# Packing the split halves of q and k by way of device memory

### What does this kernel compute?

```python
def _L0_gnn_ref(h, adj, Wq, bq, Wk, bk, Wv, bv, Wo, bo):
    q = split_heads(h @ Wq.T + bq)
    k = split_heads(h @ Wk.T + bk)
    v = split_heads(h @ Wv.T + bv)
    scale = 1.0 / np.sqrt(D_HEAD)
    scores = jnp.einsum('bhqd,bhkd->bhqk', q, k) * scale
    mask = (adj == 0)[None, None, :, :]
    scores = jnp.where(mask, -jnp.inf, scores)
    attn = jax.nn.softmax(scores, axis=-1)
    out = jnp.einsum('bhqk,bhkd->bhqd', attn, v)
    out = out.transpose(0, 2, 1, 3).reshape(b, n, D_MODEL)
    return out @ Wo.T + bo
...
x = _layernorm(x + _L0_gnn_ref(x, adj, ...), axis=-1)
x = _layernorm(x + _L1_gnn_ref(x, adj, L1_gnn_W, L1_gnn_b), axis=-1)
x = _layernorm(x + _L2_gnn_ref(x, adj, L2_gnn_W, L2_gnn_a_src, L2_gnn_a_dst), axis=-1)
x = _layernorm(x + _L3_gnn_ref(x, adj, L3_gnn_W, L3_gnn_b), axis=-1)
```

### What does the change do?

The kernel gets a small array in device memory for each chunk. A chunk's four blocks of `qk16` are stored there with one transfer of 512 KB; the sync queue waits until it has landed and then issues six loads of 128 KB, one for each of the three rows of partitions and the two sides of the operand, each for all four heads. One semaphore for a chunk takes the place of one for a head: the first score of a chunk waits for all six loads. ScalarE's next write of the high halves waits for the store of the graph before, in place of that graph's twelve transfers.

```diff
+        qk_home = [nc.dram_tensor(f"qk_home{c}", [4, P, N], F16, kind="Internal").ap() for c in range(NC)]
...
-        packed = [sem(f"packed{h}") for h in range(H)]
+        packed = [sem(f"packed{c}") for c in range(NC)]
+        qk_left = [sem(f"qk_left{c}") for c in range(NC)]
...
                 blocks = (slice(1, 3), slice(0, 3, 2), slice(1, 4, 2))
-                for g in range(4):
-                    for r in range(3):
-                        sp.dma_start(qkp[DH * r:DH * r + DH, :, 4 * c + g, :],
-                                     qk16[DH * g:DH * g + DH, c, blocks[r], :]).then_inc(packed[4 * c + g], 16)
+                sp.dma_start(qk_home[c].rearrange("k p n -> p k n"), qk16[:, c]).then_inc(qk_left[c], 16)
+                sp.wait_ge(qk_left[c], early(sp, count(16, b + 1)))
+                home = qk_home[c].rearrange("k (g d) n -> d k g n", d=DH)
+                for r in range(3):
+                    for w, k in enumerate(range(4)[blocks[r]]):
+                        sp.dma_start(qkp[DH * r:DH * r + DH, w, 4 * c:4 * c + 4, :],
+                                     home[:, k]).then_inc(packed[c], 16)
...
             def qk_high(b, n):
                 act.wait_ge(qk_ready, count(4, b, n + 1))
                 if n % 2 == 0:
-                    for g in range(4):
-                        act.wait_ge(packed[4 * (n // 2) + g], count(48, b))
+                    act.wait_ge(qk_left[n // 2], count(16, b))
...
             def scores(b, u):
                 t, g, c, _ = unit(u)
                 h = 4 * c + g
-                if u % (UNITS // 2) in range(0, GROUP, 2):
-                    pe.wait_ge(packed[h], count(48, b + 1))
+                if u % (UNITS // 2) == 0:
+                    pe.wait_ge(packed[c], count(96, b + 1))
```

### Where does the old version spend its time?

How to read it: one execution, slowest core, us unless ns; L and a number is a source line. 1 busy time by engine, 2 the same in 40 slices (tenths; PEclk the granted TensorE clock), 3 DMA queues, 4 the chain that set the end, 5 groups by cost and what they waited for, 6 DMA issues and landing times. The chain is left out here.

```text
span 1321.0 us, 32358 instructions
## 1 busy us (share of the span) xinstructions
PE 1213.4 (92%) x10208; PEld 876.6 (66%) x10208; DVE 1120.8 (85%) x2914; ACT 955.2 (72%) x2132; POOL 402.3 (30%) x327
## 2 busy tenths in 40 slices
PE   3878999999999999999999999999999999999765
PEld 1555767767676777767677676767667676767543
DVE  3866989989888998988899898989889898989774
ACT  3887877868686886878688786968878696876221
POOL 2214143240514324151432415142242515122212
PEclk9888999999999999999999999999999999999877
DMA  7111111011111100111110011111101111100000
GB/s 223 45 57 57 25 42 49 20 31 56 40 56 40 54 20 22 56 40 56 40 56 24 24 48 40 56 40 56 39 25 31 40 56 40 40 18 17 1 17 16
DMA packets 56656, 56.34 MB, mean 43 GB/s; under 512 B 7328, under 2 KB 51488, under 8 KB 56608
## 3 DMA queue, kind: packets, MB, share of 16 engines
q1 hardware_dynamic: 56608, 55.74, 14.9%
HBM read 22.15 MB, written 8.39 MB: 23 GB/s over the span
## 5 line engine op out<-in xcount | busy, mean ns | idle before, releaser
L477 ACT ACTIVATE pT<-pt_ps 128x512 f32<-128x512 f32 x512 | 304.7, 595 | 117.3 <-PE pt_ps L932 113.8
L468 ACT ACTIVATE p<-z,nmax 128x512 f32<-128x512 f32 x512 | 369.2, 721 | 10.6 <-DVE nmax L671 9.0
L671 DVE CUSTOM_DVE_ANT_0 z<-s_ps,mask 128x512 f32<-128x512 f32 x512 | 342.1, 681 | 14.3 <-issue 9.2
L932 PE MATMUL pt_ps<-ident,p 128*128 128x128 f32 x2048 | 312.4, 275 | 2.2 <-ACT pT L477 2.1
L932 PEld LDWEIGHTS pt_ps<-ident,p 128*128 128x128 f32 x2048 | 257.7, 143 | 54.6 <-issue 5.6
L925 PE MATMUL s_ps<-qkp 96*128 96x512 f16 x512 | 198.1, 387 | 25.7 <-DVE nmax L671 23.8
L947 PE MATMUL o_ps<-pT,v 128*32 128x256 f32 x2048 | 134.6, 386 | 2.8 <-ACT pT L477 2.8
L426 POOL TENSOR_SCALAR ve<-mv 128x4 f32<-128x4 f32 x64 | 12.4, 193 | 339.3 <-DVE mv L721 339.2
L726 DVE TENSOR_SCALAR res<-res,mv,rstd 128x256 f32<-128x256 f32 x256 | 102.2, 461 | 13.4 <-POOL rstd L430 12.0
L387 POOL TENSOR_TENSOR xt_l<-xt,xt_h 128x1024 f16<-128x1024 f32 x16 | 34.3, 2141 | 244.2 <-ACT xt_h L483 244.2
L405 POOL TENSOR_TENSOR qk<-qk 128x512 f16<-128x512 f32 x64 | 74.9, 1171 | 109.2 <-ACT qk L490 109.2
(11 more groups left out here) (123 smaller groups left out, 2596.8 us busy)
## 6 DMA issues: line engine op xcount, KB each, us to landing
qkp<-qk SPq DMA_DIRECT2D x384, 64.0 KB, 2.0
xt<-xT SPq DMA_DIRECT2D x16, 512.0 KB, 4.2
xr<-x SPq DMA_DIRECT2D x16, 512.0 KB, 3.3
out<-res SPq DMA_DIRECT2D x16, 512.0 KB, 3.2
zm<-adj SPq DMA_DIRECT2D x1, 1024.0 KB, 8.8
eT<-adjT SPq DMA_DIRECT2D x1, 1024.0 KB, 10.9
pT<-wq SPq DMA_DIRECT2D x1, 256.0 KB, 2.8
pT<-wk SPq DMA_DIRECT2D x1, 256.0 KB, 3.0
```

The source lines that it names most:

```text
L468: act.activation(p[:, u % RING, :], z[:, u % RING, :], ACT.Exp, bias=nmax[:, u:u + 1], scale=-1.0, accum_out=sum_p[:, sum_column(u):sum_co ...
L477: act.activation(pT[:, grp % 2, g, :, P * (t % 2):P * (t % 2) + P], pt_ps[u % 2][:].rearrange("p (k q) -> p k q", k=NT), ACT.Copy).then_in ...
L671: dve.tensor_tensor_reduce(z[:, u % RING, :], s_ps[u % 2][:], mask[:, t, :], -SCORE, -FAR, ALU.add, ALU.min, nmax[:, u:u + 1]).then_inc(z_ ...
L932: mm = pe.transpose(pt_ps[u % 2][:, P * k:P * k + P], p[:, u % RING, P * k:P * k + P], ident[:])
```

### What were the times without the change?

| | |
|---|---|
| time, median of 3 runs (us) | 1320.2 (1318.07 to 1320.22) |
| span of the profiled execution (us) | 1321.0 |
| TensorE busy | 1213.4 us, 92% |
| VectorE busy | 1120.8 us, 85% |
| ScalarE busy | 955.2 us, 72% |
| GpSimd busy | 402.3 us, 30% |
| DMA packets, bytes | 56656, 56.34 MB, mean 43 GB/s |
| device memory read, written | 22.15 MB, 8.39 MB |
| TensorE's idle time that ended with a transfer into qkp, whole span | 3.4 us, 3 times |
| the same in the window 0 to 120 us | 3.4 us, 3 times |

### Did it help?

Run time stayed within half a per cent, up by 0.34%.

| | before | after |
|---|---|---|
| time, median of 20 runs each (us) | 1320.28 (1315.75 to 1325.15) | 1325.31 (1320.97 to 1329.82) |
| ratio to before, 95% interval | | 1.0034, 1.0021 to 1.0048 |
| span of the profiled execution (us) | 1321.0 | 1324.4 |
| DMA packets, bytes | 56656, 56.34 MB | 70479, 73.10 MB |
| device memory read, written | 22.15 MB, 8.39 MB | 47.32 MB, 25.17 MB |

A forecast was written before the change was run, and what follows sets the result against it. TensorE was taken to set the pace (92% busy), with the loop unaffected and only the start delayed: 5.5 us at the first score, 3.5 us kept. Sum: 1320.2 + 3.5 = 1323.7 us, range 1319.0 to 1327.5.

The forecast's parts named there:

- The loop does not feel the change: Twelve loop steps: q and k lie ready some 25 us before use; the longer way adds well under 10 us.
- The step of 66 us: Loop step length assumed; a chunk's 16 score steps take about half of it, leaving data ready some 25 us early.
- The size of the delay at the first score: Start: store landed about 25.0 us, six issues of 0.6 us, landing 2.0 to 2.6 us; first score near 30.7, 5.5 late.
- Part of the delay is taken up right after: After the first score: VectorE's idle 1.30 us and head 1's 2.4 us wait take up part, leaving 3.5 of 5.5 us.
- The 3.5 us kept for the end: Delay left from the start, with everything after following in program order; added to 1320.2 us.
- Slack in the setup work as the way to no loss: Other side: setup slack hides most delay, dropped waits give TensorE 2 us in the loop; 1318.5 us, faster 0.09.
- Trip or joint wait: First chunk: store lands in 3.2 us, then six loads, all heads landing together; one delay of 5.5 us.

### Why was the prediction right?

The kernel became slower by 0.34% (interval 0.21% to 0.48%), about 4.5 us. The prediction had forecast 3.5 us, 1323.7 us against 1325.31 us measured. **The main cause is the start: the first score of the first graph comes 9.14 us after the first transfer of its operand is issued, where it came 3.48 us after it, and the end moves with it.** Four runs show this. With that one chunk alone sent through device memory, in a kernel that is otherwise the old one, the ratio was 1.0031 (1.0011 to 1.0051). With that chunk alone packed the old way, in the changed kernel, it was 1.0005 (0.9986 to 1.0025). With two more trips to device memory for that chunk alone the first score came another 6.6 us later and the ratio rose to 1.0096 (1.0063 to 1.0128). With the old direct transfers, and only the first score made to wait for all four heads, it was 1.0032 (1.0013 to 1.0051).

- *The loop does not feel the change.* Right: a step of the loop takes 76.38 us before and after, and TensorE has no wait for the operand after the start. With the trip to device memory made twice in every later graph the step still took 76.37 us and the ratio was 1.0038 (1.0022 to 1.0053), at 69 GB/s in the loop where the old kernel moves 40 GB/s. The step of 66 us that the prediction used was wrong; the stores of the output, one a step, give 76.4 us. With this step its own sum, from the last transfers at 1148.1 us to the last scores at 1207.7 us less half a step and 2.0 us of landing, leaves the data ready some 19 us before their use (an estimate) and not 25 us. The conclusion stands, as the added way is only a few microseconds long.
- *The size of the delay at the first score.* Right in its sum by luck: 5.5 us forecast, 5.24 us in the two traces. The store was said to land at 25.0 us, and its loads could be issued at 24.23 us. Six issues were reckoned at 0.6 us each; they took 2.70 us together, 0.45 us each. So the last load was issued at about 26.5 us and not 28.2 us. Its landing was reckoned at 2.0 to 2.6 us; the first score came at 30.42 us, 3.9 us after that issue, though loads of this kind landed in 3.0 us in the median. The errors cancel.
- *Part of the delay is taken up right after.* The prediction took off 2 us, for VectorE's idle 1.30 us and for the 2.4 us wait of the second head. The third row maximum is indeed 3.24 us late instead of 5.24 us, but only VectorE gave this: the idle 1.30 us, and 0.83 us because its first row maximum used to wait for the conversion of the mask. The second head's wait gave nothing, since its matmuls waited for VectorE until 27.72 us as well. By the third store of the output the kernel after was 4.90 us late in its trace, so that these 2 us are not seen to last. The 3.5 us kept for the end came out a little small against 4.5 us measured, which the interval (2.8 to 6.3 us) does not tell apart.
- *Slack in the setup work as the way to no loss.* The runs show no such slack: with two more trips for the first chunk the loss grew by about 8 us, give or take between 4 and 5 us, for 6.6 us of further delay.
- *Trip or joint wait.* The prediction counted both without parting them. With the first chunk stored and then loaded head by head the first score came 5.67 us after the first issue: about 2.2 us are the trip, and about 3.5 us more come with the wait for the heads that the first score does not read. The two parts do not simply add up: with direct transfers and the joint wait alone the first score came 9.43 us after the first issue, 5.95 us more than in the old kernel, because twelve direct issues take 7.77 us and six loads 2.70 us. Whether the part of the trip alone costs time at the end stays open: the run by heads gave 1.0028 (1.0006 to 1.0051), too wide to say.

In the runs with a late first score most of the first scores also took 609 ns where the loop's take 382 ns. How much of the 4.5 us comes by way of these slower matmuls and how much by way of the late start itself no run parts.

The Trainium skill, page "Perfetto Trace Analysis", section "DMA Optimizations", says that smaller transfers may let some of the work start sooner and so end the whole task sooner where the DMA engines have room. The traces agree as to the start: loaded in pieces by head, the first score came 5.67 us after the first issue and not 9.14 us; whether the kernel ends sooner by it, that run's time does not show. The Trainium skill, page "DMA: Bandwidth & Descriptors", section "Two DMAs through the same engine are not ordered", says that a transfer that reads what an earlier one wrote has to be issued after the earlier one's completion is seen. The changed kernel waits so, and its trip is served in full, 2.95 us from the issue of the store to the issue of the first load in this trace; no run here left that wait out.

### What carries over to other kernels?

In a software pipeline, cost a change of transfers twice: in the loop, where data that lie ready many microseconds early make a longer way free, and at the first use in the whole program, where little hides it and most of the delay goes on to the end. Fewer and larger transfers with one semaphore also mean that the first consumer waits for the last byte; if the loop profits from them, the first pass can keep its small pieces with a wait for each: here that brought the ratio from 1.0034 back to 1.0005. Before counting saved issues as a gain, look whether the queue that issues them is ever what others wait for.

### What was not expected of the hardware?

- Here the sync queue took less time to issue a transfer that reads device memory than one from SBUF to SBUF of half the size: 432 ns in the median for 128 KB against 597 ns for 64 KB. With 64 KB pieces read from device memory twelve issues took 5.50 us, against 7.77 us for the direct ones.
- The start differs between executions of the same work by about 2 us. Where the 128x512 projections of the first graph took 0.63 us each (the kernel before and after), the first issue came at 21.70 and 21.28 us; in the run with a joint wait and direct transfers, where they took 0.38 us, it came at 19.62 us. Matmuls of the scores took 609 ns in that run from 30 to 40 us, at a granted clock of 0.50, and take 382 ns in the loop at 1.00. By about the same proportion the projections of 0.63 us ran at the lower level (1.2 GHz), although the granted clock reads 1.00 from 16 to 21 us in all three traces: at the start a matmul's time tells more than that column.
- Whole executions of the old kernel spanned 1312.3 to 1324.3 us in 35 runs, so the spans of two single traces cannot show a loss of 4.5 us; the ratios over many runs do, and the times from the first issue on show where it arises.
